# Decoder layer on one core: gate and up in three PSUM places, GpSimd quantises x for three batches, one maximum for each batch

**Profiler page.** The page is one execution under the profiler, slowest core; times in us unless marked ns, Lnnn a source line. Parts: engine busy times, 40 slices in busy tenths (PEclk is TensorE's granted clock), DMA queues, the critical chain, the costliest instruction groups (busy, mean ns, idle before and its releaser), DMA issues.

```text
span 294.8 us, 4762 instructions
## 1 busy us (share of the span) xinstructions
PE 213.4 (72%) x1696; PEld 118.9 (40%) x1697; DVE 187.3 (64%) x558; ACT 142.7 (48%) x171; POOL 103.9 (35%) x142
## 2 busy tenths in 40 slices
PE   2597999998998978999999799993766145523110
PEld 1353355454355534445555445652446011113110
DVE  1716626616888877898744547644593678878982
ACT  2054555644677765448675646730133054435432
POOL 6204413356543775064974324541033100000211
PEclk9867999999999999999999999999599655555555
DMA  6900013303100000000000000000000000000112
GB/s 186 298 0 0 3 29 101 107 25 113 49 3 0 2 1 2 2 0 0 2 3 0 2 0 0 2 2 1 0 1 2 0 0 0 0 0 1 36 37 71
DMA packets 12372, 7.99 MB, mean 27 GB/s; under 512 B 696, under 2 KB 11452, under 8 KB 12348
## 3 DMA queue, kind: packets, MB, share of 16 engines
q1 hardware_dynamic: 11096, 6.28, 7.7%
q10 hardware_dynamic: 1252, 1.40, 1.5%
HBM read 5.37 MB, written 2.31 MB: 26 GB/s over the span
## 4 chain that ended last, share of the span: by engine, by line
PE 42%; DVE 27%; ACT 12%; issue 10%; POOL 4%; DMA 3%; ACTq 1%; POOLq 0%; DVEq 0%
PE ring L989 11%; ACT PT L494 6%; PE avb L1001 6%; PE banks L1100 5%; PE banks L1118 4%; PE banks L957 3%; DVE X L641 3%; DMA wo_sb<-in_L_xattn_Wo_dram 3%; PE banks L1017 2%; DVE ssum L832 2%; ACT PT L497 2%; DVE stat L635 2%; PE banks L1025 2%; DVE spread_qk L891 2%; DVE hmaxs L894 2%
## 5 line engine op out<-in xcount | busy, mean ns | idle before, releaser
L494 ACT ACTIVATE PT<-ring 128x2048 f32<-128x2048 f32 x32 | 60.1, 1878 | 39.5 <-PE ring L989 39.5
L989 PE MATMUL ring<-spread_qk 32*128 32x256 f32 (+3 forms) x512 | 48.2, 467 | 6.1 <-ACT PT L494 3.9
L1001 PE MATMUL avb<-PT,v_aug 128*32 128x256 f32 (+3 forms) x512 | 41.5, 439 | 0.7 <-issue 0.7
L989 PEld LDWEIGHTS ring<-spread_qk 32*128 32x128 f32 x512 | 21.9, 184 | 27.9 <-issue 12.4
L431 POOL TENSOR_SCALAR_AFFINE_SELECT PT<-PT 128x512 f32<-128x512 f32 x32 | 20.6, 646 | 30.5 <-ACT PT L494 24.0
L427 POOL TENSOR_SCALAR_AFFINE_SELECT PT<-PT 128x512 f32<-128x512 f32 x32 | 20.0, 648 | 19.2 <-ACT PT L494 19.2
L472 POOL TENSOR_TENSOR rstd<-mv,neg_half 128x4 f32<-128x4 f32 x4 | 4.0, 1008 | 55.1 <-DVE mv L631 55.1
L497 ACT ACTIVATE PT<-ring 128x1024 f32<-128x1024 f32 x16 | 16.4, 1026 | 10.3 <-PE ring L989 10.2
L461 POOL TENSOR_TENSOR s<-s,srec 128x616 f32<-128x616 f32 x12 | 14.6, 1218 | 15.6 <-DVE srec L834 15.5
L1001 PEld LDWEIGHTS avb<-PT,v_aug 128*32 128x32 f32 x512 | 12.8, 109 | 18.1 <-issue 13.0
L1065 PE MATMUL banks<-w_qkv_sb,xT 128*128 128x384 f32 x32 | 15.6, 611 | 5.2 <-DMA w_qkv_sb<-in_L_attn_W_qkv_dram 5.2
(11 more groups left out here) (165 smaller groups left out, 403.5 us busy)
## 6 DMA issues: line engine op xcount, KB each, us to landing
xT<-in_x_turned_dram SPq DMA_DIRECT2D x4, 256.0 KB, 5.7
X<-in_x_dram SPq DMA_DIRECT2D x4, 256.0 KB, 9.5
folded<-vo_d SPq DMA_DIRECT2D x4, 256.0 KB
out_dram<-X SPq DMA_DIRECT2D x4, 256.0 KB, 2.3
vo_d<-late SPq DMA_DIRECT2D x2, 308.0 KB
vo_d<-s SPq DMA_DIRECT2D x2, 308.0 KB
wk_sb<-in_L_xattn_Wk_dram ACTq DMA_DIRECT2D x1, 256.0 KB, 6.2
wqT<-in_wq_turned_dram ACTq DMA_DIRECT2D x1, 256.0 KB, 6.8
```

What stands on the lines that cost most here:

```text
L494: nc.scalar.activation(PT[:, u % NPT, :, 512 * r:512 * r + 512], ring[:, :, :], ACT.Exp).then_inc(probs_ready, 1)
L989: last = pe.matmul(ring[:, i, col:col + S - kt * P], km[32 * i:32 * i + 32, b % 2, j, kt * P:(kt + 1) * P], qm[32 * i:32 * i + 32, b % 2, ...
L1001: last = pe.matmul(avb[32 * i:32 * i + 32, kt * P:S], v_aug[:, b % 2, kt, v0:v0 + 2 * VW], PT[:, u % NPT, i, COL[kt]:COL[kt] + S - kt * P] ...
```

**Starting point.**

| what | value |
|---|---|
| time, median of 3 runs | 296.26 us (295.85 to 297.39) |
| time of the profiled execution | 296.69 us, its span 294.8 us |
| TensorE (matmul) busy | 213.4 us, 72% |
| VectorE busy | 187.3 us, 64% |
| ScalarE busy | 142.7 us, 48% |
| GpSimd busy | 103.9 us, 35% |
| VectorE busy from 237.9 to 262.2 us | 19.7 of 24.3 us |
| GpSimd busy from 237.9 to 262.2 us | 0.0 us |
| TensorE clock from 237.9 us to the end | 0.50 of full speed, 1.2 GHz |

**Reference program.**

```python
def _act_fake_quant(x, clip_factor):
    scale = jax.nn.sigmoid(clip_factor) * jnp.max(jnp.abs(x)) / QMAX      # QMAX = 127
    return jnp.clip(_ste_round(x / scale), -QMAX - 1.0, QMAX) * scale
...
xq = _act_fake_quant(x, clip_x[0])
gate = jnp.einsum('bsh,ih->bsi', xq, _weight_fake_quant(w_gate))
up = jnp.einsum('bsh,ih->bsi', xq, _weight_fake_quant(w_up))
h = _act_fake_quant(jax.nn.silu(gate) * up, clip_down[0])
return jnp.einsum('bsi,hi->bsh', h, _weight_fake_quant(w_down))
...
x = _layernorm(x + _L0_attn_ref(...)); x = _layernorm(x + _L0_xattn_ref(...)); x = _layernorm(x + _L0_ffn_ref(...))
```

**Change tried.**

- The product's two inputs stand in three places of PSUM in turn instead of two: banks 0 and 1 of ring, banks 2 and 3 of ring, and avb with the third bank of banks. There are three silu buffers instead of two. TensorE and ScalarE wait for the product three chunks back instead of two.
- GpSimd runs the three quantising passes of x for batches 1, 2 and 3, after the scale is known; VectorE runs those of batch 0 only.
- VectorE takes one absolute maximum over the three chunks of a batch after its third product, for batches 0 to 2. For the last batch it takes one over the first two chunks before the third product, and one over the third chunk.
- Because the maximum reads all 128 partitions of the third chunk, of which 96 are written, GpSimd first sets the other 32 partitions of that chunk to zero for all batches (2,048 elements each), after the last norm's rstd.

```diff
-        silu = PT_flat[:, 0:2 * S].rearrange("p (a n) -> p a n", a=2)
-        xq_f = PT_flat[:, 2 * S:4 * S].rearrange("p (a n) -> p a n", a=2)
+        silu = PT_flat[:, 0:3 * S].rearrange("p (a n) -> p a n", a=3)
+        xq_f = PT_flat[:, 3 * S:5 * S].rearrange("p (a n) -> p a n", a=2)
...
-        ring_ff = ring[:, :, :].rearrange("p (a m) n -> p a (m n)", a=2)
+        gate_up = [(ring[:, 0, :], ring[:, 1, :]), (ring[:, 2, :], ring[:, 3, :]), (avb[:, :], banks[:, 2, :])]
...
+            pool.wait_ge(rstd2_ready, B)
+            pool.wait_ge(scores_ready, FILLS)
+            pool.memset(HF[IROWS[IC - 1]:P, IC - 1, :], 0.0).then_inc(idle_rows, 1)
+            pool.wait_ge(idle_rows, 1)
+            pool.wait_ge(gscale_ready, 1)
+            for b in range(1, B):
+                if b >= 2:
+                    pool.wait_ge(xqT_psum, b - 1)
+                f = xq_f[:, b % 2, :]
+                after(pool.tensor_scalar(f, X[:, b * T:(b + 1) * T, :].rearrange("p t d -> p (t d)"), xscale[:, 1:2], QMAX,
+                                         ALU.mult, ALU.min))
+                after(pool.tensor_scalar(f, f, -QMAX - 1.0, ROUND, ALU.max, ALU.add))
+                pool.tensor_scalar(xq_b[:, b % 2, 0:S], f, ROUND, None, ALU.subtract).then_inc(xq_ready, 1)
...
-                    if n >= 2:
-                        act.wait_ge(h_ready, n - 1)
-                    nc.scalar.activation(silu[0:rows, n % 2, :], ring_ff[0:rows, n % 2, 0:S], ACT.Silu,
+                    if n >= 3:
+                        act.wait_ge(h_ready, n - 2)
+                    nc.scalar.activation(silu[0:rows, n % 3, :], gate_up[n % 3][0][0:rows, :], ACT.Silu,
                                          scale=gscale[0:rows, c:c + 1]).then_inc(silu_ready, 1)
...
-            def x_steps(b):
-                if b >= 2:
-                    dve.wait_ge(xqT_psum, b - 1)
-                f = xq_f[:, b % 2, :]
-                xb = tiles(b).rearrange("p t d -> p (t d)")
-                after(v.tensor_scalar(f, xb, xscale[:, 1:2], QMAX, ALU.mult, ALU.min))
-                after(v.tensor_scalar(f, f, -QMAX - 1.0, ROUND, ALU.max, ALU.add))
-                v.tensor_scalar(xq_b[:, b % 2, 0:S], f, ROUND, None, ALU.subtract).then_inc(xq_ready, 1)
-
-            x_steps(0)
-            dve.wait_ge(xq_ready, 1)
+            f = xq_f[:, 0, :]
+            after(v.tensor_scalar(f, tiles(0).rearrange("p t d -> p (t d)"), xscale[:, 1:2], QMAX, ALU.mult, ALU.min))
+            after(v.tensor_scalar(f, f, -QMAX - 1.0, ROUND, ALU.max, ALU.add))
+            v.tensor_scalar(xq_b[:, 0, 0:S], f, ROUND, None, ALU.subtract).then_inc(first_xq_ready, 1)
+            dve.wait_ge(idle_rows, 1)
             for b in range(B):
-                if b + 1 < B:
-                    x_steps(b + 1)
                 for c in range(IC):
                     n = IC * b + c
                     rows = IROWS[c]
                     dve.wait_ge(silu_ready, n + 1)
                     hs = HF[0:rows, c, b * S:(b + 1) * S]
-                    v.scalar_tensor_tensor(hs, ring_ff[0:rows, n % 2, S:2 * S], gscale[0:rows, IC + c:IC + c + 1],
-                                           silu[0:rows, n % 2, :], ALU.mult, ALU.mult).then_inc(h_ready, 1)
-                    dve.wait_ge(h_ready, n + 1)
-                    last = v.tensor_reduce(hmaxs[0:rows, n:n + 1], hs, AX.X, ALU.max, apply_absolute_value=True)
+                    v.scalar_tensor_tensor(hs, gate_up[n % 3][1][0:rows, :], gscale[0:rows, IC + c:IC + c + 1],
+                                           silu[0:rows, n % 3, :], ALU.mult, ALU.mult).then_inc(h_ready, 1)
+                    if b == B - 1 and c == IC - 2:
+                        dve.wait_ge(h_ready, n + 1)
+                        v.tensor_reduce(hmaxs[:, b:b + 1], HF[:, 0:IC - 1, b * S:(b + 1) * S], AX.XY, ALU.max,
+                                        apply_absolute_value=True)
+                dve.wait_ge(h_ready, IC * (b + 1))
+                if b < B - 1:
+                    v.tensor_reduce(hmaxs[:, b:b + 1], HF[:, :, b * S:(b + 1) * S], AX.XY, ALU.max,
+                                    apply_absolute_value=True)
+                else:
+                    last = v.tensor_reduce(hmaxs[0:IROWS[IC - 1], B:B + 1], HF[0:IROWS[IC - 1], IC - 1, b * S:(b + 1) * S],
+                                           AX.X, ALU.max, apply_absolute_value=True)
             after(last)
...
-                    if n >= 2:
-                        pe.wait_ge(h_ready, n - 1)
+                    if n >= 3:
+                        pe.wait_ge(h_ready, n - 2)
                     for m in range(2):
-                        last = pe.matmul(ring_ff[0:r, n % 2, m * S:(m + 1) * S], wgT[:, m, c * P:c * P + r],
+                        last = pe.matmul(gate_up[n % 3][m][0:r, :], wgT[:, m, c * P:c * P + r],
                                          xqT[:, b * S:(b + 1) * S], start=True, stop=True)
```

More of the change, by code:

```diff
@@ L146, in decoder_kernel @@
         PT_flat = PT[:, :, :, :].rearrange("p a i n -> p (a i n)")
-        silu = PT_flat[:, 0:2 * S].rearrange("p (a n) -> p a n", a=2)
-        xq_f = PT_flat[:, 2 * S:4 * S].rearrange("p (a n) -> p a n", a=2)
-        xq_b = PT_flat[:, 4 * S:5 * S].bitcast(BF16).rearrange("p (a n) -> p a n", a=2)
-        hq_f = PT_flat[:, 5 * S:5 * S + 2 * IC * S].rearrange("p (a c n) -> p a c n", a=2, c=IC)
+        silu = PT_flat[:, 0:3 * S].rearrange("p (a n) -> p a n", a=3)
+        xq_f = PT_flat[:, 3 * S:5 * S].rearrange("p (a n) -> p a n", a=2)
+        xq_b = PT_flat[:, 5 * S:6 * S].bitcast(BF16).rearrange("p (a n) -> p a n", a=2)
+        hq_f = PT_flat[:, 6 * S:6 * S + 2 * IC * S].rearrange("p (a c n) -> p a c n", a=2, c=IC)
         ring = es.enter_context(nc.psum_tensor("ring", [P, G, 512], F32))
-        ring_ff = ring[:, :, :].rearrange("p (a m) n -> p a (m n)", a=2)
         avb = es.enter_context(nc.psum_tensor("avb", [P, S], F32))
@@ L201, in decoder_kernel @@
             sem("amax_ready"), sem("amaxT_psum"), sem("amax1_ready"), sem("amaxb_psum"))
-        xq_ready, xqT_psum, xqT_ready = sem("xq_ready"), sem("xqT_psum"), sem("xqT_ready")
+        first_xq_ready, xq_ready, xqT_psum, xqT_ready = (
+            sem("first_xq_ready"), sem("xq_ready"), sem("xqT_psum"), sem("xqT_ready"))
+        idle_rows = sem("idle_rows")
         gscale_ready = sem("gscale_ready")
@@ L1130, in x_turn @@
             def x_turn(b):
-                pe.wait_ge(xq_ready, b + 1)
+                if b == 0:
+                    pe.wait_ge(first_xq_ready, 1)
+                else:
+                    pe.wait_ge(xq_ready, b)
                 if b >= 2:
```

**Effect.** Slower: a run takes 0.6% more time than it did.

The changed kernel took 297.76 us (median of 42 runs, 296.19 to 301.82) against 296.06 us for the kernel before (42 runs, 294.03 to 299.97). The ratio is 1.006, with a 95% interval of 1.0041 to 1.0079: slower by about 1.8 us. The forecast was 3.5 us faster.

What follows compares the result with a forecast made beforehand. The prediction expected a ScalarE and TensorE loop of about 4.4 us a batch to bind the gate-and-up stage, above VectorE's 3.9 us. Sum: 296.26 - 4.4 (stage) + 0.9 (contention) = 292.8 us, range 290.8 to 295.0.

Steps and rivals of the forecast that it cites:

- where the prediction had 17.2: Stage from first product to last maximum: 240.58 to 257.8 us, ending there instead of at 262.2.
- the term of 0.70 us for a quantising pass on GpSimd: GpSimd's quantising of x for batches 1 to 3: three passes at 0.70 us, 2.1 us a batch.
- the first need of x: First x batch quantised by GpSimd: wanted about 3.6 us after the scale is there, so GpSimd has time.
- the prediction's own loop: ScalarE and TensorE in gate-and-up: copy 0.5, matmul pair 0.86, turn 0.6, two pairs 1.72, silu 0.68; about 4.4 us.
- The strongest rival of the prediction: Overlapped VectorE passes double, GpSimd's passes take three times their row: 297.9 us; chance of slower 0.05.
- VectorE's lengthened passes at 2.7 us: Strongest rival: every VectorE pass overlapped with GpSimd, four normalising and three quantising, doubles, losing 2.7 us.
- the waits at about 3 us: Strongest rival: TensorE's turns of x wait another 3 us or so for GpSimd's slower passes.
- the whole gain of 4.4: Gate-and-up stage: last maximum ends at 257.8 instead of 262.2 us, a gain of 4.4 us.
- 0.9 us for both: Contention of GpSimd's memset with the last normalising and its quantising with VectorE's batch 0: 0.9 us, up to 2.7.
- A maximum over 1,536 elements: VectorE's single maximum of a batch: about 1.75 us instead of 3 x 0.69.
- the prediction's 17.4 us for the products and maxima before: VectorE in the stage of the kernel before: 12 x (0.76 + 0.69) = 17.4 us, the rest quantising and idle.

**Why the prediction was wrong.**

The prediction said 292.8 us, 3.5 us faster; the kernel took 297.76 us against 296.06, 1.8 us (0.6%) slower. Below, "the stage" runs from the first product of gate and up to the end of the last maximum, and "the way into the stage" from the end of GpSimd's rstd (reciprocal standard deviation) for the last norm before the feed-forward part to the first product.

**Main cause.** GpSimd's quantising passes take 2.07, 1.93 and 1.50 us, 5.7 us for a batch with their gaps, where the prediction had 0.70 us each and 2.1 us for a batch. They became the chain of the stage, which takes 21.78 us, as long as before (21.63), where the prediction had 17.2. With multiply and add in the same nine passes, and nothing else altered (clipping left out), a pass took 0.62 to 0.90 us, the stage 16.54 us (17.20 in a second such kernel, in which the granted clock rose a batch later), and the kernel 1.66% less than the one before instead of 0.6% more. With GpSimd's part alone added to the kernel before, batches followed at 5.69 us, so neither the third place nor the single maximum causes the pace. Nor do they help it: that kernel and the changed one with its memset moved need the same 31.7 us for the way into the stage and the stage together.

**The step that failed.** It is the term of 0.70 us for a quantising pass on GpSimd. The 0.70 us came from a row that matched in engine, instruction name, shape and type. It was a multiply with an add. Nine forms side by side in one run showed 0.62 us for multiply with add, 1.5 us for any single operation tried, and 1.9 to 2.2 us for every other pair. So the row was right and its use for other operations was not. The prediction then compared the passes only with the first need of x, about 3.6 us after the scale, and said that GpSimd has time for them. In the changed kernel the x of the second batch (batch 1, counted from 0) was ready 6.0 us after the scale (236.97 to 242.97), and each later one 5.7 us after the one before, longer than the 4.4 us that the prediction's own loop takes.

The strongest rival of the prediction put GpSimd's passes at three times their row, with a chance of 0.05 for any slower kernel. The length of a pass came out so, but the rival put it down to overlap with VectorE, and overlap is not the cause: a first pass took 2.22 us beside VectorE's quantising and 2.00 us later, and with multiply and add the passes beside the same neighbours took 0.62 to 0.90 us. That its 297.9 us lies near the measured 297.76 is chance: it put VectorE's lengthened passes at 2.7 us, which cost 1.8, and the waits at about 3 us, where GpSimd's long passes took back the whole gain of 4.4. (Its terms as written add up to 297.6.)

**Why it is slower and not merely the same.** The memset of the 32 idle partitions started 0.02 us after VectorE's last normalising began, and held it: the four passes took 2.48 us instead of 1.11. With the memset moved ahead of the rstd they took 1.11 us again, and the way into the stage went from 11.30 to 9.93 us. A further 0.43 us remain over the 9.50 us of the kernel before; 0.37 of them are the quantising of the first batch beside GpSimd's first pass (0.80 instead of 0.43 us for VectorE's second pass, and nothing for its third). Together 1.8 us, as much as the timed loss; the prediction took 0.9 us for both. The stage itself adds 0.15 us in the traces. The Trainium skill, "SBUF — State Buffer", section "SBUF: two separate sides", says that VectorE in a two-port mode and GpSimd take turns on a shared pair of ports, whole instruction by whole instruction. The memset agrees: one pass lasted 1,906 ns beside 1,800 ns of memset. The quantising doesn't: GpSimd's pass ran from 237.14 to 239.36 us, and VectorE's third pass, inside it at 238.35, took its usual 0.43 us. For that pair the measurement decides. Beside GpSimd's passes of multiply and add that same third pass took 0.72 us.

**What was right.** A maximum over 1,536 elements takes 1.75 us, as estimated. The loop that binds once x comes in time is ScalarE's copy, TensorE's pairs and turn and the silu: 4.42 us a batch in the kernel with both repairs (multiply and add on GpSimd, and the memset moved ahead of the rstd), 4.4 in the prediction. That kernel needs 17.20 us for the stage, where the prediction had 17.2 (240.58 to 257.8), and ran 3.5 us below the one before (ratio 0.9882, 0.9823 to 0.9941). So the value of the other parts was sized rightly, but only for a quantising of x that is in time. Its way into the stage is 10.23 us, 0.73 more than before; with the memset out of the way, 0.65 of that are VectorE's second and third quantising pass beside GpSimd's (0.80 and 0.71 us instead of 0.43 each). A small slip on which nothing hangs: the prediction's 17.4 us for the products and maxima before is about 0.7 too high, as a product that follows a maximum directly takes 0.67 us of the chain and not 0.76.

**What undoing the GpSimd part gives.** With VectorE quantising again and the rest of the change kept, the kernel was still 0.54% slower than before. Its way into the stage was 1.38 us longer, by the memset, and its stage 0.79 us (22.42), as the batches followed at 6.98 us instead of 6.44. The single maximum sits ahead of the next quantising there, on the chain, while the maxima before filled time in which VectorE waited. Three places and one maximum are no gain by themselves.

**Open.** The kernel with multiply and add ran 4.9 us below the one before by its ratio (interval 3.7 to 6.1), and its trace accounts for 3.0; where the rest lies was not found. Over all of its eleven runs the mean is 293.7 us against 297.0, 3.3 us less, so part of the rest may lie in the runs that the ratio takes in. Their mean granted clock was 0.868 to 0.901 and that of the profiled one 0.869, so most had a higher clock than the trace shows. Why a GpSimd pass of multiply and add holds VectorE's third pass, and a longer one does not, is open too.

**What to carry to other kernels.**

A row prices an instruction only with its operations: before moving elementwise work to GpSimd, find a row with the same pair of operations, or rewrite the pass as multiply with add (a subtraction as an addition of the negative) where the arithmetic allows it. A minimum or a maximum can't be rewritten so: the kernels with multiply and add leave out the clipping of x for three of the four batches. They show what the time hangs on, and are no replacement where values have to be clipped. Work put on GpSimd beside VectorE's float32 passes over SBUF, even a memset that nobody waits for, can lengthen them (by 1.37 us here) and has to be placed against the chain. Moved to where VectorE waited 2.14 us for TensorE, the same memset cost nothing that the trace shows. When work leaves an engine, ask whether its new owner finishes a round within the round of the loop that is left: here 5.7 us against 4.4.

**What the runs showed of the hardware that was not expected.**

- GpSimd's tensor_scalar over 128 x 512 elements takes 0.62 us for multiply with add, about 1.5 us for add, multiply, minimum or subtract alone, and 1.93 to 2.00 us for the other pairs that were tried (2.21 for multiply with maximum, beside VectorE's passes); in multiply with add, a scalar from SBUF adds about 0.07 us. A single operation costs more than multiply with add. The Trainium skill, "GPSIMD Engine Reference", section "Engine selection", calls one-input work on GpSimd roughly line-rate. The trace agrees for multiply with add (0.62 us, VectorE's passes take 0.43) and not for the other forms, which take 3.2 to 4.5 times VectorE's pass (0.43 us, or 0.48 with a scalar from SBUF).
- A VectorE pass of 0.34 us beside a GpSimd memset of 1.80 us took 1.91 us. Beside a GpSimd pass of 2.2 us a VectorE pass of 0.43 us took 0.80 or was not lengthened at all; beside GpSimd's passes of multiply and add, of 0.66 to 0.90 us, two such passes took 0.80 and 0.72 us.
